# Lowering scores under the top-64 threshold and inverting the sums on GpSimd, with exponentials and output products issued a pair later

## The chip, the cores and the metric

The kernel runs on one core of one Trainium2 chip, in f32 throughout. The metric is the device time of one execution in microseconds (us).

## What is computed

The input x is (16, 256, 128): 16 sequences of 256 rows. A talking-heads attention stack of depth 2 comes first, then a linear attention and a mixture of experts that the change doesn't touch. Of the reference, this is the part that matters:

```python
dots = jnp.einsum('bhid,bhjd->bhij', q, k) * SCALE           # 16 heads, j = 32 memory keys + 256
dots = jnp.einsum('bhij,hk->bkij', dots, pre)                # heads mixed
dots = jnp.where(causal[None, None], neg, dots)
vk = jax.lax.top_k(dots, TOPK)[0][..., -1:]                  # TOPK = 64
dots = jnp.where(dots < vk, neg, dots)
attn = jax.nn.softmax(dots, axis=-1)
attn = jnp.einsum('bhij,hk->bkij', attn, post)               # heads mixed again
out = jnp.einsum('bhij,bhjd->bhid', attn, v)
...
x = a + x                                                    # then layer norm, a 128-512-128 MLP, x = f + x
```

## The kernel before

**Steps, tiles, pairs.** One layer of one sequence is a step. A hardware loop of four turns runs eight steps per turn, 32 in all; two sequences alternate, so that the MLP of one lies beside the attention of the other. A step has 32 tiles t = 0 to 31 of 8 query rows by 16 heads (128 partitions) by `width(t)` = 8(t+1)+32 keys, 40 to 288. They are worked in pairs (t, t+1) with t even, and every engine's program is written out pair by pair: what is called iteration t below is what an engine's program holds for the even number t.

**A tile's way.** The scores of all heads lie in `dots`; a DMA gathers a tile (`gathered`); TensorE mixes the heads (`pe_mix`, L546); ScalarE copies the bank to `scores(n)` (`mixed_early` for t < 12, one of XS = 6 buffers of `mixed` above; `act_copy`, L600 and L602); GpSimd adds the causal mask (`pool_mask`, L769). VectorE finds the 64 largest of each row (`dve_top`): rounds r = 0, 8, 16, ... of MAX8 into `top` and MATCH_REPLACE8 (L672 to L693). The first ten tiles are negated ("low": the 8 to 56 smallest are taken out instead) and tiles with at most 64 keys (t < 4) need no search. ScalarE takes the exponentials (`act_exp`, L607 to L614) against the row maximum `nmax`, which is known after the first round, or for low tiles from a minimum (`dve_low`, L646) that VectorE takes a step earlier. VectorE then zeroes the exponentials under the threshold and sums the rest in one SCALAR_TENSOR_TENSOR (L702) and inverts the sums of the pair (`dve_inverse`, L642). GpSimd scales the second mixing matrix by that (`pool_spost`, L774), TensorE multiplies (`pe_post`, L553; two buffers, so a tile waits for the product two tiles back), ScalarE copies to `pT` (`act_probs`, L623).

**Side work.** Everything else of a step hangs on fixed iterations by `side_plan`: on TensorE `av1` (products with v of the step before, L459) at t = 2 and 6, `wo1` (L470) at 10, the MLP's transpose (`turn_ff`, L478) and up at 14, down (L495) at 16, `av0` at 18 and 24, the transpose for the next step (`turn_qkv`, L478) and the projections q and k (L504, L505) at 20, `dots0` (L441) at 22, `dots1` at 26 and 28, `wo0` at 28, v (L513) at 30. ScalarE empties the four side banks in the same iterations. VectorE adds `wo1` to the stream and takes its statistics in pair 14 after round 24 (`ADD_WO1`), adds `down` ahead of pair 18, and adds `wo0` in pair 30 after round 40; GpSimd turns statistics into a normalised tile (`pool_norm`, L755 to L759). Tiles are mixed two iterations (four tiles) ahead of their search, and the next step's first twelve in iterations 24 to 28 (`mix_plan`).

**Two kinds of steps.** In half of the steps (s = 0, 3, 4, 7 of a turn) the next step starts a new sequence: its statistics are taken twice, `new` at iteration 18 and `qkv` at 20. In the others `qkv` comes at 18.

```python
                    for k in mixing(n // TILES, n % TILES):
                        pe_mix(pe, k)
                    if n:
                        pe_post(pe, n - 2)
                        pe_post(pe, n - 1)
                    for name, k in PLAN[n % TILES] + PLAN[n % TILES + 1]:
                        pe_side(pe, n // TILES, name, k)
```

## Time and profile before

| | |
|---|---|
| median of 3 runs | 4986.55 us (4986.09 to 4988.71) |
| the profiled execution: its time | 4985.18 us |
| its span, first to last instruction | 4983.4 us |
| mean granted TensorE clock | 0.787 |
| PE, DVE, ACT, POOL busy | 78%, 84%, 42%, 21% |

PE is TensorE, DVE VectorE, ACT ScalarE, POOL GpSimd. The loop over steps fills the span from about 58 to 3968 us; the rest belongs to the two later layers. Times inside a step are read from one step in the middle of the second turn, which starts at 1179.92 us with the first MAX8 of its pair 4 and ends at 1300.64 us with that of the next.

### The profile page before, as it was taken

What the parts mean: (1) busy time and instruction counts of PE and PEld (TensorE: products, weight loads), DVE (VectorE), ACT (ScalarE), POOL (GpSimd) and SP (SyncE); (2) the same over time, 40 slices, a digit from 0 to 9 for tenths busy, and PEclk for the clock granted to TensorE, in tenths of its full rate; (3) what the DMA queues carried; (4) which work ended last, traced back from release to release, by engine and by line L of the source; (5) the groups of instructions that cost most, each with busy time, mean ns of one, the idle gap of its engine ahead of it and who ended that gap; (6) DMA issues with size and microseconds to landing.
All of it is one profiled execution on the core that took longest, in us unless ns stands there. A gap on an engine that the chain in (4) does not pass through costs nothing. (4 is left out here: it accounts for less than half of the span.)

```text
span 4983.4 us, 86969 instructions
## 1 busy us (share of the span) xinstructions
PE 3867.0 (78%) x22038; PEld 2763.2 (55%) x22038; DVE 4170.9 (84%) x23456; ACT 2072.3 (42%) x6762; POOL 1022.9 (21%) x2760
## 2 busy tenths in 40 slices
PE   5787778777877887777777877777788758898688
PEld 3555555545555555555555555555555437765477
DVE  4999999989999999899999998999999832365522
ACT  3444444434444444444444443444444313322133
POOL 1222222222222222222222222222222121011110
PEclk8878877777788778777887786788777759877699
DMA  2111111111111111111111111111111010000000
GB/s 76 26 25 26 24 24 24 26 22 24 24 24 25 27 24 22 23 26 25 26 24 26 24 18 28 25 25 24 26 25 24 14 37 1 1 1 1 1 1 18
DMA packets 176831, 110.35 MB, mean 22 GB/s; under 512 B 74946, under 2 KB 173380, under 8 KB 176324
## 3 DMA queue, kind: packets, MB, share of 16 engines
q1 hardware_dynamic: 176324, 104.64, 11.8%
q8 instruction: 190, 3.11, 0.3%
q14 instruction: 317, 2.60, 0.2%
HBM read 16.52 MB, written 2.10 MB: 4 GB/s over the span
## 5 line engine op out<-in xcount | busy, mean ns | idle before, releaser
L684 DVE MATCH_REPLACE8 left<-top,left 128x112 f32<-128x112 f32 (+17 forms) x5408 | 1522.2, 288 | 0.0
L693 DVE MAX8 top<-left 128x8 f32<-128x112 f32 (+18 forms) x5600 | 1481.7, 304 | 3.3
L553 PE MATMUL bank<-spost,e 128*128 128x128 f32 (+15 forms) x2816 | 600.6, 352 | 355.5 <-POOL spost L774 355.5
L774 POOL TENSOR_SCALAR spost<-post,rtotal 128x128 f32<-128x128 f32 x1024 | 429.8, 430 | 1789.6 <-DVE rtotal L642 1308.9
L546 PE MATMUL bank<-gathered,pre 128*128 128x288 f32 (+30 forms) x2048 | 581.4, 406 | 212.5 <-DMA gathered<-dots 177.6
L553 PEld LDWEIGHTS bank<-spost,e 128*128 128x128 f32 (+15 forms) x2816 | 427.8, 209 | 524.4 <-POOL spost L774 410.6
L546 PEld LDWEIGHTS bank<-gathered,pre 128*128 128x128 f32 x2048 | 404.8, 236 | 364.5 <-DMA gathered<-dots 241.7
L602 ACT COPY mixed<-bank 128x136 f32<-128x136 f32 (+19 forms) x640 | 203.0, 336 | 783.3 <-PE bank L546 436.6
L623 ACT COPY pT<-bank 128x128 f32<-128x128 f32 (+11 forms) x1536 | 326.5, 262 | 291.8 <-PE bank L553 285.0
L684 DVE MATCH_VALUE_LOAD left<-top,left 128x8 f32 x5408 | 406.3, 75 | 4.4
L607 ACT ACTIVATE e<-mixed,nmax 128x136 f32<-128x136 f32 (+19 forms) x640 | 265.4, 463 | 303.8 <-DVE nmax L687 303.4
L441 PE MATMUL bank<-kT,qT 64*128 64x288 f32 (+1 forms) x2112 | 374.3, 474 | 17.2 <-ACT dots L570 16.3
L459 PE MATMUL bank<-pT,v 128*64 128x128 f32 x3136 | 341.6, 325 | 3.3 <-PEq L924 3.3
L441 PEld LDWEIGHTS bank<-kT,qT 64*128 64x128 f32 x2112 | 276.7, 230 | 94.9 <-ACT dots L570 51.3
L570 ACT COPY dots<-bank 128x288 f32<-128x288 f32 (+1 forms) x1056 | 293.1, 354 | 38.0 <-PE bank L441 31.8
L769 POOL TENSOR_TENSOR mixed<-mixed,causal 128x8 f32<-128x8 f32 x640 | 127.2, 202 | 801.7 <-ACT mixed L602 794.9
L702 DVE SCALAR_TENSOR_TENSOR e<-mixed,top,e 128x136 f32<-128x136 f32 (+19 forms) x640 | 251.4, 428 | 30.4 <-ACT e L607 29.1
L459 PE MATMUL bank<-pT_short,v 32*64 32x128 f32 x2080 | 264.8, 337 | 0.0
L459 PEld LDWEIGHTS bank<-pT,v 128*64 128x64 f32 x3136 | 192.2, 154 | 101.6 <-issue 99.8
L504 PE MATMUL bank<-xnT,wq 128*128 128x256 f32 x528 | 199.7, 467 | 27.4 <-ACT xnT L573 27.4
L1351 DVE TENSOR_SCALAR exT<-bank,eb 128x260 f32<-128x260 f32 x64 | 31.3, 490 | 198.8 <-PE bank L1244 198.8
L553 PE MATMUL bank<-spost,e_early 128*40 128x128 f32 (+11 forms) x768 | 145.0, 306 | 63.8 <-POOL spost L774 34.0
(201 smaller groups left out, 6356.3 us busy)
## 6 DMA issues: line engine op xcount, KB each, us to landing
gathered<-dots SPq DMA_DIRECT2D x32, 144.0 KB
gathered<-dots SPq DMA_DIRECT2D x32, 140.0 KB
gathered<-dots SPq DMA_DIRECT2D x32, 136.0 KB
v<-in_mem_v SPq DMA_DIRECT2D x33, 128.0 KB, 2.3
gathered<-dots SPq DMA_DIRECT2D x32, 132.0 KB
gathered<-dots SPq DMA_DIRECT2D x32, 128.0 KB
ew<-in_ew SPq DMA_DIRECT2D x16, 256.0 KB, 5.3
gathered<-dots SPq DMA_DIRECT2D x32, 124.0 KB
```

Source lines behind the costliest of these rows:

```text
L441: nc.tensor.matmul(bank[:, 0:WI[half]], qT[lo:lo + DH, h // 2, half * P:(half + 1) * P], kT[lo:lo + DH, h // 2, 0:WI[half]], start=True, s ...
L459: last = nc.tensor.matmul(side_bank[b][lo:lo + DH, c * P:(c + 1) * P], v[base(k):base(k) + m, stream, k, h * DH:(h + 1) * DH], pT[half][k] ...
L546: nc.tensor.matmul(mix_bank[k % 2][:, 0:w], pre[:, now[n // TILES], :], gathered[:, k % DR, 0:w], start=True, stop=True).then_inc(s_mix, 1)
L553: last = nc.tensor.matmul(post_bank[n % 2][base(k):base(k) + m, k * P:(k + 1) * P], powers(n)[:, j:j + m], spost[:, n % 2, :], start=True, ...
L570: act.copy(dots[half][:, n, :], bank[:, 0:WI[half]]).then_inc(free, 1)
L602: act.copy(scores(n), mix_bank[k % 2][:, 0:w]).then_inc(s_x, 1)
L607: act.activation(powers(n), scores(n), ACT.Exp, bias=column(nmax, n)).then_inc(s_e, 1)
L623: last = act.copy(pT[half][k][rows, :, at:at + ROWS], post_bank[n % 2][rows, k * P:(k + 1) * P].rearrange("p (h i) -> p h i", i=ROWS))
L684: at[n] = link(dve.match_replace(to, top[:, n % TOPS, r - 8:r], source, TAKEN))
L693: at[n] = link(dve.max(top[:, n % TOPS, r:r + 8], source))
L702: at[n] = link(dve.scalar_tensor_tensor(out=powers(n), in0=scores(n), scalar=top[:, n % TOPS, c:c + 1], in1=powers(n), op0=ALU.is_le if is ...
L774: pool.tensor_scalar(spost[:, n % 2, :], post[:, now[n // TILES], :], column(rtotal, n), 1.0, ALU.mult, ALU.mult).then_inc(s_spost, 1)
```

## The change

After it, VectorE stores no masked exponentials and inverts nothing, except that the last pair of a step (t = 30, 31) keeps its SCALAR_TENSOR_TENSOR. For a tile with more than 64 keys and t < 30 (`is_cut`: 26 tiles of a step), the last MAX8 signals `s_thr`; GpSimd makes `below` = (score < threshold) x MASKED (`pool_below`) and adds it to the scores (`pool_cut`), and the exponential runs on the lowered scores, with ScalarE's own accumulation of the sum. GpSimd inverts the sums of a pair by a power of -1 ahead of `spost`. The exponentials of pair t move from iteration t to t + 2. Up to iteration 4 TensorE, ScalarE and GpSimd do the products of the pair before as they did (`POSTS_FIRST`); after it they do them behind the iteration's side work, and on GpSimd behind cut and masks. VectorE now waits before pair t until GpSimd has lowered pair t - 4, whose slots of `top` it overwrites (TOPS = 4). XS becomes 8. `down` and the statistics for the next step move from ahead of pair 18 (and of 20) into it, after round 8.

```diff
-DR, XS, ES, TOPS = 4, 6, 4, 4
+DR, XS, ES, TOPS = 4, 8, 4, 4
...
+def is_cut(n):
+    return TOPK < width(n % TILES) and not is_last(n)
...
+def is_last(n):
+    return n % TILES >= TILES - 2
...
+def post_plan():
+    plan = {t: [t - 2, t - 1] for t in range(0, TILES, 2)}
...
-MIX_PLAN, LOW_PLAN = mix_plan(), low_plan()
+MIX_PLAN, LOW_PLAN, POST_PLAN = mix_plan(), low_plan(), post_plan()
+POSTS_FIRST = 4
 FIRST_LOWS = 6
-ADD_WO1, BRING, ADD_DOWN, KMEM, ADD_WO0 = 14, 16, 18, 18, 30
+ADD_WO1, ADD_DOWN, ADD_WO0, QKV_NEW = (14, 24), (18, 8), (30, 40), (20, 8)
+BRING, KMEM = 16, 18
...
+            def summed(eng, n):
+                if is_last(n):
+                    eng.wait_ge(s_sum, lates(n + 1))
+                else:
+                    exp_done(eng, n)
...
-                    act.wait_ge(s_r, pairs(last))
+                    summed(act, last)
...
             def act_exp(act, n):
+                if is_cut(n):
+                    act.wait_ge(s_cut, cuts(n + 1))
                 if not is_low(n):
                     act.wait_ge(s_nmax, highs(n + 2) // 2 if n % 2 == 0 else highs(n + 1) // 2)
+                    if is_cut(n):
+                        act.activation(powers(n), scores(n), ACT.Exp, bias=column(nmax, n),
+                                       accum_out=column(total, n)).then_inc(s_e, 1)
+                        return
                     act.activation(powers(n), scores(n), ACT.Exp, bias=column(nmax, n)).then_inc(s_e, 1)
                     return
                 act.wait_ge(s_low, lows(n + 1))
-                if width(n % TILES) <= TOPK:
-                    act.activation(powers(n), scores(n), ACT.Exp, bias=column(nmax, n), scale=-1.0,
-                                   accum_out=column(total, n)).then_inc(s_elow, 1)
-                else:
-                    act.activation(powers(n), scores(n), ACT.Exp, bias=column(nmax, n), scale=-1.0) \
-                       .then_inc(s_elow, 1)
+                act.activation(powers(n), scores(n), ACT.Exp, bias=column(nmax, n), scale=-1.0,
+                               accum_out=column(total, n)).then_inc(s_elow, 1)
...
-            def dve_inverse(dve, n):
-                wait(dve, s_spost, n + 2 - TILES)
-                pair = slice(n % TILES, n % TILES + 2)
-                dve.reciprocal(rtotal[:, pair], total[:, pair]).then_inc(s_r, 1)
...
+                    wait(dve, s_thr, cuts(n - 1))
+                    if n >= TOPS and is_cut(n - TOPS):
+                        dve.wait_ge(s_cut, cuts(n - TOPS + 1))
...
-                        at[n] = link(dve.max(top[:, n % TOPS, r:r + 8], source))
-                    if t == ADD_WO1 and r == 24:
+                        found = dve.max(top[:, n % TOPS, r:r + 8], source)
+                        if is_cut(n) and r + 8 > cut(n % TILES):
+                            found.then_inc(s_thr, 1)
+                        else:
+                            at[n] = link(found)
+                    if (t, r) == ADD_WO1:
                         dve_finish(dve, s)
-                    if t == ADD_WO0 and r == 40:
+                    if (t, r) == ADD_DOWN:
+                        dve_down(dve, s)
+                    dve_prepare(dve, s, (t, r))
+                    if (t, r) == ADD_WO0:
                         dve_wo(dve, s, 0, s % 2)
                 for n in picky:
+                    if is_cut(n):
+                        continue
                     c = cut(n % TILES)
                     exp_done(dve, n)
                     dve.wait_ge(s_dve, at[n])
-                    at[n] = link(dve.scalar_tensor_tensor(
+                    dve.scalar_tensor_tensor(
                         out=powers(n), in0=scores(n), scalar=top[:, n % TOPS, c:c + 1], in1=powers(n),
-                        op0=ALU.is_le if is_low(n) else ALU.is_ge, op1=ALU.mult, accum_out=column(total, n)))
-                if picky:
-                    dve.wait_ge(s_dve, at[picky[-1]])
-                else:
-                    exp_done(dve, both[1])
-                dve_inverse(dve, both[0])
+                        op0=ALU.is_ge, op1=ALU.mult, accum_out=column(total, n)).then_inc(s_sum, 1)
...
+            def pool_below(pool, n):
+                c = cut(n % TILES)
+                pool.wait_ge(s_thr, cuts(n + 1))
+                wait(pool, s_cut, cuts(n - 1))
+                pool.tensor_scalar(below[:, n % 2, 0:width(n % TILES)], scores(n), top[:, n % TOPS, c:c + 1],
+                                   -MASKED if is_low(n) else MASKED, ALU.is_gt if is_low(n) else ALU.is_lt,
+                                   ALU.mult).then_inc(s_below, 1)
+            def pool_cut(pool, n):
+                pool.wait_ge(s_below, cuts(n + 1))
+                pool.tensor_tensor(scores(n), scores(n), below[:, n % 2, 0:width(n % TILES)], ALU.add) \
+                    .then_inc(s_cut, 1)
             def pool_spost(pool, n):
-                pool.wait_ge(s_r, pairs(n))
+                if n % 2 == 0:
+                    summed(pool, n)
+                    summed(pool, n + 1)
+                    wait(pool, s_spost, n + 2 - TILES)
+                    pair = slice(n % TILES, n % TILES + 2)
+                    pool_link(pool, pool.tensor_tensor(rtotal[:, pair], total[:, pair], minus_one[:, :], ALU.pow))
...
-                        if n:
-                            pe_post(pe, n - 2)
-                            pe_post(pe, n - 1)
+                        if n % TILES <= POSTS_FIRST:
+                            for k in posting(n // TILES, n % TILES):
+                                pe_post(pe, k)
...
+                        if n % TILES > POSTS_FIRST:
+                            for k in posting(n // TILES, n % TILES):
+                                pe_post(pe, k)
...
-                        if n % TILES != EARLY:
-                            for k in mixing(n // TILES, n % TILES):
-                                act_copy(act, k)
-                        for k in lowering(n // TILES, n % TILES):
-                            act_exp(act, k)
-                        for k in (n, n + 1):
-                            if not is_low(k):
+                        s, t = n // TILES, n % TILES
+                        for k in mixing(s, t):
+                            act_copy(act, k)
+                        for k in lowering(s, t):
+                            if not is_cut(k):
                                 act_exp(act, k)
-                        if n % TILES == EARLY:
-                            for k in mixing(n // TILES, n % TILES):
-                                act_copy(act, k)
-                        late = n % TILES == FIRST_HIGH - 2
-                        for k in range(n - 4 if n % TILES == FIRST_HIGH else n - 2, n):
-                            if k >= 0 and not late:
+                        if t and is_cut(n - 2):
+                            act_exp(act, n - 2)
+                            act_exp(act, n - 1)
+                        if t == TILES - 2:
+                            act_exp(act, n)
+                            act_exp(act, n + 1)
+                        if t <= POSTS_FIRST:
+                            for k in posting(s, t):
                                 act_probs(act, k)
-                        for name, k in ACT_PLAN[n % TILES] + ACT_PLAN[n % TILES + 1]:
-                            act_side(act, n // TILES, name, k)
+                        for name, k in ACT_PLAN[t] + ACT_PLAN[t + 1]:
+                            act_side(act, s, name, k)
+                        if t > POSTS_FIRST:
+                            for k in posting(s, t):
+                                act_probs(act, k)
...
-                            n = TILES * s + t
-                            if n:
-                                pool_spost(pool, n - 2)
-                                pool_spost(pool, n - 1)
+                            done_now = [TILES * s + k for k in (t - 2, t - 1) if t and is_cut(k)]
+                            if t <= POSTS_FIRST:
+                                for n in posting(s, t):
+                                    pool_spost(pool, n)
...
+                            for n in done_now:
+                                pool_below(pool, n)
+                            for n in done_now:
+                                pool_cut(pool, n)
+                            pool_finish(pool, s, t)
+                            pool_prepare(pool, s, t)
                             for k in mixing(s, t):
                                 pool_mask(pool, k)
-                            pool_finish(pool, s, t)
-                            pool_prepare(pool, s, t)
+                            if t > POSTS_FIRST:
+                                for n in posting(s, t):
+                                    pool_spost(pool, n)
```

The order of the programs is shown at three places; L593 is `pe_post`, L586 `pe_mix`, L834 to L836 `pool_spost`, L819 and L825 `pool_below` and `pool_cut` of the changed kernel.

TensorE before, a step's end: wo0 (L470), iteration 30's mixing, products of tiles 28 and 29 (L553), then v (L513), then the products of 30, 31 and the next step's 0.

```order
L470 MATMUL bank<-wo,oT 128x128 x8
L546 MATMUL bank<-gathered,pre 128x152
L546 MATMUL bank<-gathered,pre 128x160
L553 MATMUL bank<-spost,e 128x128 x2
L553 MATMUL bank<-spost,e 8x128
L553 MATMUL bank<-spost,e 128x128 x2
L553 MATMUL bank<-spost,e 16x128
L513 MATMUL bank<-wv,xnT 128x512 x4
L513 MATMUL bank<-wv,xnT 32x512 x2
```

TensorE after, the same place, from the changed kernel.

```order
L593 MATMUL bank<-spost,e 128x128
L593 MATMUL bank<-spost,e 120x128
L593 MATMUL bank<-spost,e 128x128 x2
L586 MATMUL bank<-gathered,pre 128x152
L586 MATMUL bank<-gathered,pre 128x160
L553 MATMUL bank<-wv,xnT 128x512 x4
L553 MATMUL bank<-wv,xnT 32x512 x2
L593 MATMUL bank<-spost,e 128x128 x2
L593 MATMUL bank<-spost,e 8x128
L593 MATMUL bank<-spost,e 128x128 x2
L593 MATMUL bank<-spost,e 16x128
```

The products of tiles 28 and 29 have moved behind v (now L553), so that those of 28 to 31 and of the next step's 0 and 1 stand in one row behind it.

TensorE before, iteration 20: mixing, products of tiles 18 and 19, transpose for the next step, projections.

```order
L546 MATMUL bank<-gathered,pre 128x240
L553 MATMUL bank<-spost,e 128x128
L553 MATMUL bank<-spost,e 56x128
L553 MATMUL bank<-spost,e 128x128
L553 MATMUL bank<-spost,e 64x128
L478 MATMUL bank<-ident,xh 128x128 x2
L504 MATMUL bank<-xnT,wq 128x256
```

TensorE after, from the mixing and from the end of the projections on.

```order
L586 MATMUL bank<-gathered,pre 128x240
L518 MATMUL bank<-ident,xh 128x128 x2
L544 MATMUL bank<-xnT,wq 128x256
```

```order
L545 MATMUL bank<-xnT,wk 128x256
L593 MATMUL bank<-spost,e 128x128
L593 MATMUL bank<-spost,e 56x128
L593 MATMUL bank<-spost,e 128x128
L593 MATMUL bank<-spost,e 64x128
```

The products of 18 and 19 no longer stand ahead of the transpose, but behind the last projection.

GpSimd before, from iteration 30's masks on: the seven pairs of `spost` up to iteration 12 follow each other.

```order
L769 TENSOR_TENSOR mixed<-mixed,causal 128x8 x2
L774 TENSOR_SCALAR spost<-post,rtotal 128x128 x14
```

GpSimd after, the same place.

```order
L812 TENSOR_TENSOR mixed<-mixed,causal 128x8 x2
L834 TENSOR_TENSOR rtotal<-total,minus_one 128x2
L836 TENSOR_SCALAR spost<-post,rtotal 128x128 x2
L834 TENSOR_TENSOR rtotal<-total,minus_one 128x2
L836 TENSOR_SCALAR spost<-post,rtotal 128x128 x2
L834 TENSOR_TENSOR rtotal<-total,minus_one 128x2
L836 TENSOR_SCALAR spost<-post,rtotal 128x128 x2
L834 TENSOR_TENSOR rtotal<-total,minus_one 128x2
L836 TENSOR_SCALAR spost<-post,rtotal 128x128 x2
L819 TENSOR_SCALAR below<-mixed_early,top 128x72
L819 TENSOR_SCALAR below<-mixed_early,top 128x80
L825 TENSOR_TENSOR mixed_early<-mixed_early,below 128x72
```

The four pairs of `spost` (tiles 28 to 31, then 0 to 3 of the next step) stand ahead of the first `below` of the next step, that of tiles 4 and 5.

## Rows read from the trace of the kernel before

**Rows 1.** The page: span, and each engine's busy time (share), instructions.

```profile
span 4983.4 us, 86969 instructions
PE 3867.0 (78%) x22038; PEld 2763.2 (55%) x22038; DVE 4170.9 (84%) x23456; ACT 2072.3 (42%) x6762; POOL 1022.9 (21%) x2760
```

**Rows 2.** Busy time (count) by stretch of the step: length, engines, granted clock, DMA.

```profile
core 0: us, PE busy (x) PEld busy (x) DVE busy (x) ACT busy (x) POOL busy (x), PEclk, DMA share, GB/s
1179.92:1209.60 29.68, 20.18 (x166) 13.45 (x166) 29.20 (x219) 8.75 (x33) 6.82 (x20) 0.91 0.14 24
1209.60:1240.19 30.59, 20.04 (x101) 13.74 (x101) 29.01 (x183) 12.38 (x35) 9.40 (x23) 0.72 0.17 26
1240.19:1295.94 55.75, 50.09 (x236) 37.79 (x237) 53.48 (x283) 29.97 (x112) 9.39 (x32) 0.71 0.13 22
```

**Rows 3.** VectorE, pairs 6 and 26 ending: start, length, what, count [idle before].

```profile
1185.55 0.29 DVE L702 SCALAR_TENSOR_TENSOR e_early<-mixed_early,top,e_early 128x88 f32<-128x88 f32 x1
1186.21 0.44 DVE L672 MAX8 top<-mixed_early 128x8 f32<-128x104 f32 x2
...
1287.07 0.49 DVE L702 SCALAR_TENSOR_TENSOR e<-mixed,top,e 128x264 f32<-128x264 f32 x1 [1.39 <-ACT e L607]
1288.11 0.28 DVE L668 TENSOR_TENSOR left<-mixed 128x140 f32<-128x140 f32 x1
```

**Rows 4.** VectorE: the step's two ends, the adds of wo1 and down.

```profile
1179.92 0.38 DVE L672 MAX8 top<-mixed_early 128x8 f32<-128x72 f32 x2
...
1209.60 0.26 DVE L724 TENSOR_TENSOR z<-z,bank 128x128 f32<-128x128 f32 x1
...
1223.18 0.36 DVE L702 SCALAR_TENSOR_TENSOR e<-mixed,top,e 128x168 f32<-128x168 f32 x1
...
1225.17 0.42 DVE L729 TENSOR_TENSOR z<-z,bank 128x256 f32<-128x256 f32 x1 [1.10 <-PE bank L497]
1226.43 0.25 DVE L668 TENSOR_TENSOR left<-mixed 128x92 f32<-128x92 f32 x1
...
1300.64 0.38 DVE L672 MAX8 top<-mixed_early 128x8 f32<-128x72 f32 x2
```

**Rows 5.** TensorE in order of time: iteration 20, step's end.

```profile
1235.90 2.75 PE L553 MATMUL bank<-spost,e 128*128 128x128 f32 x8 [4.71 <-POOL spost L774]
1238.57 0.69 PE L478 MATMUL bank<-ident,xh 128*128 128x128 f32 x2
1240.19 1.19 PE L504 MATMUL bank<-xnT,wq 128*128 128x256 f32 x2 [0.93 <-ACT xnT L573]
...
1293.27 1.89 PE L553 MATMUL bank<-spost,e 128*128 128x128 f32 x12
1301.06 2.02 PE L553 MATMUL bank<-spost,e 128*128 128x128 f32 x12 [0.44 <-POOL spost L774]
```

**Rows 6.** ScalarE in order of time: iteration 30.

```profile
1293.66 1.43 ACT L614 ACTIVATE e_early<-mixed_early,nmax 128x80 f32<-128x80 f32 x5
1295.00 0.94 ACT L607 ACTIVATE e<-mixed,nmax 128x280 f32<-128x280 f32 x2
...
1297.27 2.14 ACT L587 COPY v<-bank 128x512 f32<-128x512 f32 x4
```

**Rows 7.** GpSimd by group: busy, mean ns | idle before, releasers.

```profile
L774 POOL TENSOR_SCALAR spost<-post,rtotal 128x128 f32<-128x128 f32 x1024 | 429.8, 430 | 1789.6 <-DVE rtotal L642 1308.9 <-PE bank L553 331.2 <-issue 145.7
L759 POOL TENSOR_SCALAR xh<-z,rstd,shift 128x128 f32<-128x128 f32 x132 | 103.8, 793 | 7.3
L1400 POOL TENSOR_TENSOR weigh<-put,score 128x520 f32<-128x520 f32 x64 | 67.9, 1083 | 316.5 <-DVE put L1343 316.5
L756 POOL TENSOR_TENSOR rstd<-vare,minus_half 128x2 f32<-128x2 f32 x83 | 61.0, 735 | 6.9
```

**Rows 8.** TensorE in a step of the other kind: the transpose for the next.

```profile
1478.89 0.66 PE L478 MATMUL bank<-ident,xh 128*128 128x128 f32 x2 [1.21 <-POOL xh L759]
```

More of the change, by code:

```diff
@@ L54, in highs, with cuts, lates @@
     return n - lows(n)
+def is_cut(n):
+    return TOPK < width(n % TILES) and not is_last(n)
+def cuts(n):
+    return sum(1 for i in range(TILES) if is_cut(i)) * (n // TILES) + sum(1 for i in range(n % TILES) if is_cut(i))
+def is_last(n):
+    return n % TILES >= TILES - 2
+def lates(n):
+    return 2 * (n // TILES) + max(n % TILES - (TILES - 2), 0)
 def wides(n):
     return n // TILES * (TILES - EARLY) + max(n % TILES - EARLY, 0)
-def pairs(n):
-    return n // 2 + 1
 def packed(t):
@@ L409, in stats_qkv @@
             def stats_qkv(s):
[L411 removed]
+                return QKV_NEW if (s, "new") in ln_order else ADD_DOWN
             def mixing(s, t):
```

27 lines of the change are left out of this document (16 added, 11 removed).

## The prediction

> **What bounds the kernel now.** The page comes first [rows 1]: VectorE is busy 84% of a span that holds 1015 us of later layers in which the search has no part; inside the loop the three stretches of one step give it 29.2 of 29.7 us, 29.0 of 30.6 and 53.5 of 55.8 [rows 2]. So the search paces the steps. But TensorE is close behind: in the third stretch it works 50.1 of 55.8 us at a granted clock of 0.71, that is, with 58% of the time at the lower of its two levels (1.2 of 2.4 GHz). The order of time then shows who is late for whom. VectorE waits 1.39 us for an exponential at the end of pair 26 [rows 3] and 1.10 us for `down` [rows 4]; TensorE waits 4.71 us for `spost` ahead of the products of tiles 18 and 19, behind which the next step's transpose and projections are queued [rows 5]. Two loops thus run through a step, VectorE's own and a chain over TensorE, ScalarE and GpSimd, with only a few us between them.
>
> For the chain I use three points of the step of [rows 4]: its start S = 1179.92, the add of wo1 at X = 1209.60 (S+29.7), and the next start 1300.64 (X+91.0, step 120.7). MLP, projections, `dots`, mixing and v all hang on X.
>
> **What VectorE loses.** From the first SCALAR_TENSOR_TENSOR of a pair to the next pair's first instruction it is 0.66 us at 88 and 96 keys and 1.04 at 264 and 272 [rows 3]. There are 13 such pairs in a step: 13 x 0.85 = 11.0 us, and 32 steps make 353 us. Durations on VectorE overlap, so I take distances between starts, not the sum of durations. If nothing else moved, 4985 - 353, less the small waits above, would come to about 4,615 us. The rest asks what replaces VectorE as the bound.
>
> **What GpSimd gains.** Its 26 `below` and 26 adds per step, and 16 inversions. The inversion is the power in [rows 7]: 0.74 us. For `below` the nearest row is `spost` (TENSOR_SCALAR with one column as scalar), 0.43 us at 128 columns; the other end is the normalisation with two, 0.79 us. I take `spost`, because `below` too has one column and one constant: 0.35 us at 80 columns, 0.55 at 190. For the add, the two-input row gives 1.08 us at 520 columns and so about 0.32 at 80. This is some 26 x 1.0 + 16 x 0.74 = 38 us on top of 26 per step: GpSimd does not become the bound by its load. A pair is lowered 1.5 us after its search at 80 keys, 2.4 at 190.
>
> A rule speaks against handing VectorE's work over: the Trainium skill (GPSIMD Engine Reference, section 1) has the two engines share SBUF interfaces when VectorE's instruction has two SBUF inputs. `spost` is drawn out from about 0.37 us to its mean of 0.43 in this trace, beside just such instructions; by the rule I would add some 0.1 us per pair, 1.3 us per step, which the sum below leaves out since it is not on its path.
>
> **The second part of the step, X to the next start.** (a) The products of tiles 18 and 19 no longer stand ahead of the transpose, so the 4.71 us wait goes. What is late next is ScalarE: in iteration 20 it issues the exponentials of 18 and 19 before it passes the transposed tile on, and they wait until VectorE has ended pair 18 and GpSimd has lowered it. Pair 16 ends at X+13.6 (1223.18) less two edits of 0.8, so 12.8 with only the one after X counted; pair 18 waits in its first rounds for `down`, at X+15.6 as now; from 1226.43 to its end it took 7.8 us, and after add and statistics (1.3) 5.6 remain: X+22.5. Lowering 2.4, two exponentials 0.9, an oT and an xnT copy 1.2: projections start at X+27.1 instead of X+30.6 (1240.19). That is -3.5. (b) The products of 18 and 19 now come between the projections and everything after them: 1.9 us at the upper level, 2.75 at the lower [rows 5]; +2.0. (c) In iteration 30 ScalarE has five low exponentials less (1.43) and two wide ones more (0.94) ahead of those of 30 and 31 [rows 6]: -0.5. These ended at 1295.94 = X+86.3 and now end at X+84.3. VectorE's own search would be through pair 30 at about X+81, so it waits there; with the SCALAR_TENSOR_TENSOR of 31 the next start is X+84.9 instead of X+91.0.
>
> **The first part, start to X.** Without new waits the five edits up to pair 12 (0.66 to 0.76) take 3.5 us off 29.7: 26.2. But the wait on `top` now stands ahead of pair 8: GpSimd must have lowered tiles 4 and 5, and on its queue that comes behind `spost` of 28 to 31 and 0 to 3. Each `spost` waits for the product two tiles back, and TensorE now has v ahead of all of these products. With the exponential of 31 ending at S-0.6: ScalarE's six copies of v start then (2.14 us for four [rows 6]), TensorE ends v 2.4 us later; 28 and 29 take 1.9 and 30 and 31 2.0 [rows 5], plus some 0.4 for waits; 0 and 1, whose `spost` and copies alternate with them, 1.2; `spost` of 3 1.0; lowering 4 and 5 1.6. Sum 10.5, so pair 8 starts at S+9.9 instead of S+5.0: a wait of 4.9 us. The next, ahead of pair 10, needs 6 and 7 lowered, which stands behind `spost` of 4 and 5, whose exponentials ScalarE issues behind the copy of av1: some 7.4 us after S+9.9, against 5.3 of VectorE's pair 8: 2.2 more. Pairs 12 and 14 then find their slots free. X falls at 26.2 + 7.1 = S+33.3.
>
> **Sum.** An ordinary step: 33.3 + 84.9 = 118.2 against 120.7, -2.5. In the other kind the statistics for the next step are taken after round 8 of pair 20, not ahead of it, which gives back most of (a): the transpose, now at 1478.89 [rows 8], comes about 1 us earlier instead of 3.5 and this step gains 0.3. A turn: 4 x 2.5 + 4 x 0.3 = 11, and the first of its eight steps has no products of a step before, so it has no ring wait: 7 more. Four turns: 73 us. 4985.2 - 73 = **4912 us**; the profiled execution is 1.4 us under the median, too little to matter. Hidden and costed at nothing: GpSimd's load (TensorE's chain covers it), ScalarE's extra accumulator reads (it is busy 55 us of a step), the two further `mixed` buffers.
>
> **The rivals.** Differences under 0.2% (10 us) can't be told from no change in this kernel.
>
> *VectorE stays the bound or nearly.* The chain may be shorter than I make it. It holds 50 us of TensorE at a clock of 0.71; work with fewer pauses could be granted more, and the same work at the upper level alone would take up to 16 us less, far more than the gap of 11 to VectorE's own time. The stretch after X has its pauses where the change removes one. For it: that 4.71 us wait is the longest there. Against: the clock is low again after 1240.19, where TensorE hardly pauses. Time: 4,615 us if all of it, 4,760 if half.
>
> *The ring wait is longer, and it ends slower.* Place: ahead of pairs 8 and 10, price 7.1 us per step above. Every link is a product, a `spost` or a copy in turn. If TensorE, at 0.91 in the first stretch now [rows 2], fell to the 0.72 of the next, 20.2 us of work there would grow by 5 and some 4 of it stand on the path: +128 us, 5,040. It decides from 2.3 us per step on.
>
> *The comparison is dear on GpSimd.* At the 0.79 us for 128 columns of the other TENSOR_SCALAR, lowering takes 0.7 us more over the two ring waits and 1.2 more ahead of xnT: 1.9 us x 32 = 61, which gives 4,973, hardly faster. The Trainium skill (GPSIMD Engine Reference, section 3.1) puts about 12 cycles per element on branches that depend on data; if a comparison were one, an estimate from its 1.2 GHz is 0.8 us at 80 columns and the time about 5,055. Nothing in the trace shows a comparison there.
>
> *The change takes nothing off the loop* because the wait only changes its name: that is the same as the small gain with the first-step term absent, 4,940, and lies in the first case.
>
> **How the numbers follow.** The small gain, with its own range of 4,840 to 4,970: 0.45. VectorE still nearly the bound, 4,600 to 4,840: 0.27. Longer ring waits, 4,990 to 5,080: 0.20. Dear comparison, about 4,973 and around no change: 0.08. The range of 4,720 to 5,030 leaves out about half of the second case and a quarter of the third. Faster 0.70, same 0.09, slower 0.21.
>
> **What would show it.** Right: VectorE's busy time falls by about 350 us but its idle time in the loop grows by most of that; the first TENSOR_TENSOR or MAX8 of pairs 8 and 10 shows idle time released by GpSimd's add; the last SCALAR_TENSOR_TENSOR pair waits for ScalarE's exponential; TensorE no longer waits 4.7 us before the transpose of iteration 20; v ends before the products of 28 and 29. Wrong: VectorE without idle time in front of pair 8 (then posts or v come earlier than I walk them), a granted clock well above 0.8 in the loop, or `below` at over 0.8 us on average.

## The result: slower by 1.8%

Over four runs of each kernel in alternation the changed one takes **5076.19 us** (5069.37 to 5090.77) against 4987.63 us; the ratio is 1.0183 with a 95% interval of 1.0170 to 1.0196. The forecast was 4912 us, and 5076 also lies above its range, which ended at 5030. The profiled execution took 5090.77 us for a span of 5088.7.

The page of the changed kernel, against [rows 1]:

```profile
span 5088.7 us, 89068 instructions
PE 3962.7 (78%) x22038; PEld 2820.1 (55%) x22038; DVE 3856.9 (76%) x21280; ACT 2200.1 (43%) x7594; POOL 2501.4 (49%) x4937
L834 POOL TENSOR_TENSOR rtotal<-total,minus_one 128x2 f32<-128x2 f32 x512 | 368.9, 720 | 453.4 <-ACT e L650 238.6
L819 POOL TENSOR_SCALAR below<-mixed,top 128x136 f32<-128x136 f32 (+8 forms) x576 | 562.1, 987 | 12.6 <-DVE top L732 12.1
L825 POOL TENSOR_TENSOR mixed<-mixed,below 128x136 f32<-128x136 f32 (+8 forms) x576 | 341.4, 613 | 0.0
```

VectorE gave up 314 us of work and GpSimd took on 1479, as the change says, and yet the span grew by 105. VectorE's time became waiting; its longest groups in the loop are these (us in total, times, longest; the single waits of 26.6 and 36.9 us have their like in the kernel before, 24.5 and 35.5):

```profile
DVE z L767 <- PE bank L511: 202.1, 29, 26.6
DVE top L711 <- POOL mixed_early L825: 164.8, 32, 5.8
DVE nmax L682 <- POOL mixed_early L812: 132.4, 68, 36.9
DVE left L707 <- POOL mixed_early L825: 55.6, 35, 4.5
DVE left L707 <- POOL mixed L825: 40.5, 38, 1.8
```

The step whose rows stand ahead of the prediction is the second of the second turn; here it starts at S = 1213.13. By stretches as in [rows 2] (start to X, X to the projections, projections to the end of the exponential of tile 31), with the first step of the turn and six steps in a row behind. The add of `wo1`, X, starts at 1246.16, 0.2 us ahead of the border drawn here:

```profile
core 0: us, PE busy (x) PEld busy (x) DVE busy (x) ACT busy (x) POOL busy (x), PEclk, DMA share, GB/s
1213.13:1246.35 33.22, 23.32 (x176) 15.43 (x174) 26.56 (x195) 14.64 (x55) 21.09 (x45) 0.88 0.12 21
1246.35:1277.27 30.92, 21.25 (x100) 14.04 (x101) 30.68 (x190) 12.81 (x39) 21.46 (x41) 0.67 0.17 26
1277.27:1335.28 58.01, 51.22 (x236) 37.94 (x237) 48.63 (x250) 31.30 (x122) 28.72 (x58) 0.75 0.15 25
...
1081.12:1213.13 132.01, 104.59 (x494) 73.03 (x494) 107.68 (x638) 55.71 (x208) 73.22 (x151) 0.65 0.15 24
1213.13:1950.14 737.01, 578.42 (x3073) 405.36 (x3072) 641.14 (x3809) 354.73 (x1297) 436.40 (x871) 0.76 0.14 24
```

The same two of the kernel before:

```profile
1058.23:1179.92 121.69, 101.42 (x510) 70.76 (x510) 117.51 (x707) 56.64 (x196) 28.99 (x86) 0.72 0.16 28
...
1179.92:1898.18 718.26, 561.16 (x3072) 392.99 (x3072) 699.44 (x4217) 330.47 (x1141) 159.79 (x463) 0.79 0.15 25
```

So the first step of a turn lost 10.3 us and the next six 18.8, or 3.1 each. In those six TensorE's busy time grew by 17.3 us with the same matmuls, at a clock of 0.76 where it had 0.79: it idles as long as before (158.6 us against 157.1) and works longer. Its idle time is cut up otherwise: 18 pauses of over 4 us (82 us in all) became 6 (32 us), and 14 pauses of 1.2 to 2.6 us (23 us) became 41 (85 us). The loss appears on an engine whose work the change left alone.

The shown step is the mildest of the six. It grew by 1.9 us (120.7 to 122.6), the others by 2.4 to 4.7; the last step of the turn, into the next turn, got 1.9 us shorter. The turn lost 27 us where 18 of gain were forecast.

**Where the second part of a step goes.** TensorE in order of time, from the MLP's transpose to the projections:

```profile
1250.48 0.66 PE L518 MATMUL bank<-ident,xh 128*128 128x128 f32 x2 [6.16 <-POOL xh L802]
...
1265.66 0.44 PE L499 MATMUL bank<-pT,v 128*64 128x128 f32 x4
...
1270.35 2.70 PE L593 MATMUL bank<-spost,e 128*128 128x128 f32 x8 [1.69 <-POOL spost L836]
1272.98 1.94 PE L586 MATMUL bank<-gathered,pre 128*128 128x232 f32 x4
1274.71 0.63 PE L518 MATMUL bank<-ident,xh 128*128 128x128 f32 x2
1277.28 1.19 PE L544 MATMUL bank<-xnT,wq 128*128 128x256 f32 x2 [1.93 <-ACT xnT L613]
```

The 4.71 us wait of [rows 5] is gone from in front of the transpose, but the products of tiles 16 and 17 stand ahead of a mixing and of the transpose now, and wait for `spost`. GpSimd shows why it comes so late:

```profile
1261.95 1.70 POOL L819 TENSOR_SCALAR below<-mixed,top 128x168 f32<-128x168 f32 x2
1263.62 1.05 POOL L825 TENSOR_TENSOR mixed<-mixed,below 128x168 f32<-128x168 f32 x2
...
1266.14 1.57 POOL L802 TENSOR_SCALAR xh<-z,rstd,shift 128x128 f32<-128x128 f32 x2
1267.78 1.04 POOL L428 COPY kT<-kmem 128x256 f32<-128x256 f32 x1
...
1269.93 0.72 POOL L836 TENSOR_SCALAR spost<-post,rtotal 128x128 f32<-128x128 f32 x2
1270.62 1.82 POOL L819 TENSOR_SCALAR below<-mixed,top 128x184 f32<-128x184 f32 x2
```

Lowering 16 and 17, the normalisation, the memory keys, two masks and the inversion all stand ahead of it in one queue. ScalarE then gets its two `mixed` copies only after that mixing, the exponentials of 18 and 19 behind them at 1275.21, and the copy of `xnT` behind those. From X to the projections TensorE idles 9.9 us where it idled 10.6, and spends 21.3 us on 101 matmuls where it spent 20.0 on as many. The step ends with a wait of VectorE inside pair 30, for `wo0`:

```profile
1331.52 0.29 DVE L767 TENSOR_TENSOR z<-z,bank 128x128 f32<-128x128 f32 x1 [6.74 <-PE bank L511]
```

### The profile page after: what moved, and what is told of

It reads as the page before. It is cut to its first block and busy times, and to the rows that moved or that the text cites. A ratio compares the mean times of both kernels' runs of the same rounds, so it can differ in the third digit from the quotient of the medians.

```text
span 5088.7 us, 89068 instructions
## 1 busy us (share of the span) xinstructions
PE 3962.7 (78%) x22038; PEld 2820.1 (55%) x22038; DVE 3856.9 (76%) x21280; ACT 2200.1 (43%) x7594; POOL 2501.4 (49%) x4937
## 5 line engine op out<-in xcount | busy, mean ns | idle before, releaser
L723 DVE MATCH_REPLACE8 left<-top,left 128x112 f32<-128x112 f32 (+17 forms) x5408 | 1569.4, 306 | 0.0
L732 DVE MAX8 top<-left 128x8 f32<-128x112 f32 (+18 forms) x5600 | 1532.9, 323 | 3.3
L586 PE MATMUL bank<-gathered,pre 128*128 128x288 f32 (+30 forms) x2048 | 581.7, 404 | 202.4 <-DMA gathered<-dots 185.8
L593 PE MATMUL bank<-spost,e 128*128 128x128 f32 (+15 forms) x2816 | 566.8, 336 | 83.3 <-POOL spost L836 83.2
L834 POOL TENSOR_TENSOR rtotal<-total,minus_one 128x2 f32<-128x2 f32 x512 | 368.9, 720 | 453.4 <-ACT e L650 238.6
L586 PEld LDWEIGHTS bank<-gathered,pre 128*128 128x128 f32 x2048 | 399.7, 236 | 329.6 <-DMA gathered<-dots 245.0
L819 POOL TENSOR_SCALAR below<-mixed,top 128x136 f32<-128x136 f32 (+8 forms) x576 | 562.1, 987 | 12.6 <-DVE top L732 12.1
L593 PEld LDWEIGHTS bank<-spost,e 128*128 128x128 f32 (+15 forms) x2816 | 386.0, 192 | 290.0 <-issue 147.4
L723 DVE MATCH_VALUE_LOAD left<-top,left 128x8 f32 x5408 | 503.3, 93 | 6.1
L836 POOL TENSOR_SCALAR spost<-post,rtotal 128x128 f32<-128x128 f32 x1024 | 390.2, 391 | 147.5 <-PE bank L593 99.8
L825 POOL TENSOR_TENSOR mixed<-mixed,below 128x136 f32<-128x136 f32 (+8 forms) x576 | 341.4, 613 | 0.0
L593 PE MATMUL bank<-spost,e_early 128*40 128x128 f32 (+11 forms) x768 | 168.7, 347 | 184.2 <-POOL spost L836 169.1
L510 PE MATMUL bank<-wo,oT 128*128 128x128 f32 x1040 | 218.5, 396 | 73.8 <-ACT oT L604 73.8
L650 ACT ACTIVATE e<-mixed,nmax 128x136 f32<-128x136 f32 (+8 forms) x576 | 262.0, 458 | 23.2 <-POOL mixed L825 21.8
```

Source lines behind the costliest of these rows:

```text
L586: nc.tensor.matmul(mix_bank[k % 2][:, 0:w], pre[:, now[n // TILES], :], gathered[:, k % DR, 0:w], start=True, stop=True).then_inc(s_mix, 1)
L593: last = nc.tensor.matmul(post_bank[n % 2][base(k):base(k) + m, k * P:(k + 1) * P], powers(n)[:, j:j + m], spost[:, n % 2, :], start=True, ...
L723: at[n] = link(dve.match_replace(to, top[:, n % TOPS, r - 8:r], source, TAKEN))
L732: found = dve.max(top[:, n % TOPS, r:r + 8], source)
L819: pool.tensor_scalar(below[:, n % 2, 0:width(n % TILES)], scores(n), top[:, n % TOPS, c:c + 1], -MASKED if is_low(n) else MASKED, ALU.is_g ...
L825: pool.tensor_tensor(scores(n), scores(n), below[:, n % 2, 0:width(n % TILES)], ALU.add) \
```

## The experiments

All ratios are to the kernel before, timed in the same session (4984 to 4986 us); differences in us to the changed kernel are across sessions, in which the kernel before moved by some 3 us. "Changed" is the changed kernel, "base" the kernel before.

**1. Six buffers of thresholds** (changed, `TOPS = 6`). 

> The changed kernel with six slots of top instead of four, so that the search of a pair waits for GpSimd's lowering of the pair six tiles back and not four (the setup array stack shares memory with below to make room). Chain theory: VectorE's waits ahead of pairs 8 and 10 (165 and 56 us in all) go, but GpSimd's queue is as it was, and its normalisation in iteration 14 starts behind the lowering of tiles 12 and 13, at the earliest 1.9 us sooner per step: -60 us, about 5015. Ring theory, the wait on the slots is itself the loss: 5 + 2 us per step come back, -220 us, about 4855. No effect at all (within 10 us) would say that GpSimd's queue alone sets the step.

Measured: 5078.02 us, 1.0178 [1.0161, 1.0195], no gain. The waits on `top` and `left` are gone, pair 8 starts at S+5.3, but VectorE waits most of the time out at two other places. Its longest waits, and the six steps as above:

```profile
DVE z L767 <- PE bank L511: 232.5, 32, 25.5
...
DVE z L772 <- PE bank L537: 177.0, 33, 14.9
```

```profile
1208.64:1944.71 736.07, 597.70 (x3073) 416.52 (x3072) 644.61 (x3811) 355.53 (x1297) 434.50 (x871) 0.74 0.14 24
```

TensorE's idle time fell from 158.6 to 138.4 us and its busy time rose from 578.4 to 597.7. What the removed waits gave, a clock of 0.74 for 0.76 took. By itself the ring of thresholds is no limit. The expectation took this outcome as a sign that GpSimd's queue alone sets the step; experiment 2 speaks against that.

**2. A multiplication in place of the comparison** (changed; leaves the threshold out, so all keys stay in the softmax).

```diff
-     -MASKED if is_low(n) else MASKED, ALU.is_gt if is_low(n) else ALU.is_lt, ALU.mult)
+     0.0, ALU.mult, ALU.mult)
```

> The changed kernel with the comparison in below replaced by a product with the same column and with 0 (this leaves out the threshold: nothing is lowered). Price theory, the comparison is what makes below 0.87 us on average where 0.45 was expected: below falls to about 0.37 + 1.7 ns per column and the time to what was predicted, about 4912 (-166 us). Chain theory: the price counts only where the queue is on the path, five pairs in the first 32 us of a step (0.35 us each) and the pair ahead of iteration 18's normalisation (0.6), and some at the exponentials: -3 us per step, about 4980. If below keeps its price, the comparison is innocent and the form of the instruction costs it: no change.

Measured: 5071.16 us, 1.0166 [1.0149, 1.0183]. `below` fell from 987 to 460 ns on average, some 300 us of GpSimd's time in the `mixed` tiles, and the kernel gained 5 us, less than can be told from nothing. None of the three expected times came. The price of the comparison alone isn't the cause; what it costs once other limits are gone was not run.

**3. and 4. Two parts of the change alone**: base with only the inversion on GpSimd; base with only `down` and the statistics inside pairs 18 and 20.

> The kernel before with nothing changed but the inversion of the sums, which GpSimd does by a power of -1 ahead of spost. VectorE theory: it is the bound before, each RECIPROCAL takes 0.11 us from start to start, 512 of them: -56 us, about 4932. Chain theory against it: 0.7 us more ahead of each pair of products lands before the transpose of iteration 20, which follows the products of 18 and 19 in TensorE's queue, and gives back half: about 4960. Slower than before would say that the chain, not VectorE, already sets the kernel before.

> The kernel before with nothing changed but the place of the add of down and of the statistics for the next step: inside pair 18 (and 20) after round 8. VectorE theory: its wait of 1.1 us per step for down goes, -35 us, about 4953. Chain theory: in the half of the steps that start a sequence the transpose comes 2.9 us later, which shows as longer waits for exponentials at pairs 26 to 30; gain and loss come out even, 4975 to 4990.

Measured: 4940.13 us, 0.9914 [0.9897, 0.9930], between its two theories; and 4977.62 us, 0.9980 [0.9971, 0.9990], as the chain theory had it.

**5. Both of these** (base). 

> The kernel before with two parts of the change, the inversion on GpSimd and the additions inside pairs 18 and 20. If the two add up, as the single runs gave them (-45 and -8 us): 4925 to 4940 us, ratio 0.990. If the additions only filled a wait that the inversion also removes: 4940 to 4950.

Measured: 4913.35 us, 0.9856 [0.9840, 0.9873]: 71 us, more than the 45 and 8 apart and more than either expectation. The forecast had put the whole change here, at 4912.

**6. The late order of products alone**: kernel 5 and TensorE's products and ScalarE's copies behind the side work from iteration 6 on, masking still on VectorE. 

> The same as the kernel with inversion and additions, and TensorE's output products and ScalarE's copies of them behind the side work of the iteration from iteration 6 on, as in the changed kernel; masking stays on VectorE, so the exponentials stand in their old iteration. Theory (the masking on GpSimd, a pair later, feeds the loop; the order alone costs little): within 20 us of the kernel with inversion and additions, 4920 to 4960. Rival (the place of the products is what costs): 4990 to 5040.

Measured: 4955.86 us, 0.9942 [0.9925, 0.9958]: 42 us dearer than kernel 5, where the theory allowed 20, though its range in us holds the time. The ladder is now: inversion and adds -71, late order +42, masking on GpSimd with its exponentials a pair later +120 (4956 to 5076). That last rung holds more than the masking: GpSimd's `spost` behind masks and normalisation, VectorE's wait for a free slot of `top`, ScalarE's order of exponentials and copies, and XS from 6 to 8 (see 9).

**7. Products ahead again** (changed, only TensorE's and ScalarE's order as before). 

> The changed kernel with the output products of TensorE and their copies on ScalarE ahead of the side work again, in all iterations; thresholds, masking and inversion stay on GpSimd. Theory (a loop over the queues of TensorE, ScalarE and GpSimd sets the step, and the late masking feeds it): the exponentials of a pair still come only in the next iteration, behind the masking, so TensorE now waits for them ahead of the side work instead of behind it: 5100 to 5200 us, slower than the changed kernel. Rival (the order of products and side work is what costs): about 4980, as before. Rival (VectorE's own queue sets the step): 5076, unchanged.

Measured: 6251.44 us, 1.2542 [1.2521, 1.2563]. The direction was that of the theory, the loss of 1175 us against the changed kernel nearly ten times the most it allowed (124). TensorE's and VectorE's longest waits:

```profile
PE bank L593 <- POOL spost L836: 1248.1, 388, 5.8
```

```profile
DVE z L772 <- PE bank L537: 517.8, 33, 16.6
DVE z L767 <- PE bank L511: 335.6, 33, 26.7
```

With masking on GpSimd and its exponentials a pair later, the late order is a must in this kernel: products ahead of the side work hold up what stands behind them in TensorE's queue for one `spost`.

**8. The normalisation behind `spost` in GpSimd's iteration 18** (changed). 

> The changed kernel with one thing moved: in GpSimd's iteration 18 the normalisation and the copy of the memory keys stand behind the causal masks, the inversion and the scaled weights of pair 16, not ahead of them. Theory (GpSimd's queue makes TensorE wait 1.7 us per step ahead of the transpose): 1.7 to 2.3 us per step less, 32 steps, so 5000 to 5020 us; the projections start at 62 instead of 64.1 us of the step. Rival (the price of the work on GpSimd or VectorE's queue sets the step, or the normalisation is late in its turn): 5065 to 5090, no change.

Measured: 5140.32 us, 1.0314 [1.0297, 1.0331]. A clear miss, in the wrong direction. The step shown above, in this kernel (S = 1226.81):

```profile
1279.47 0.70 PE L499 MATMUL bank<-pT,v 128*64 128x128 f32 x4
...
1284.46 2.70 PE L593 MATMUL bank<-spost,e 128*128 128x128 f32 x8
...
1291.38 1.19 PE L544 MATMUL bank<-xnT,wq 128*128 128x256 f32 x2 [1.93 <-ACT xnT L613]
```

The 1.69 us wait is gone as expected, and the projections start at S+64.6 all the same. The `av0` matmuls in front (eight such groups of four) take 0.70 us each where they took 0.44, the lower level of the clock instead of the upper: 5.0 us for 3.0. This made the clock the suspect. It does not explain the 64 us: this step grew by only 0.5 us, and 9 of the 10 us that the second turn lost lie in its first, fourth and fifth step, where the next step starts a new sequence and two normalisations are taken. Why they lose there was not followed up.

**9. Matmuls in TensorE's waits.** Identity times identity into a bank whose content is not needed any more, issued just ahead of an instruction that is known to wait; once in the changed kernel (39 per step) and once in kernel 5 (28 per step). The two semaphores ahead of a mixing or a product are waited for in the other order, so that these matmuls fit between; what has to be done before what stays. With them kernel 5 with the eight `mixed` buffers.

```diff
+            def pe_fill(bank, at):
+                for _ in range(FILL_AT.get(at, 0)):
+                    nc.tensor.matmul(bank[:, 0:P], ident[:, :], ident[:, :], start=True, stop=True)
...
                 bank, full = acquire(pe, s, (name, 0))
+                pe_fill(bank, kind)
                 pe.wait_ge(s_norm, norms(s, kind))
```

> The changed kernel with such matmuls in its own waits (5 ahead of tile 6, 4 ahead of the output projection, 5 ahead of tile 10, 12 ahead of the transpose behind the feed-forward norm, 2, 3, 3, 4 and 1 elsewhere). Theory: the loss of the changed kernel lies half in the clock (TensorE's own time per step grew by 3 us while its waits stayed 26 us), so 4900 to 5020 us and a mean clock above 0.82 where it was 0.766. Rival (late masks and weights on GpSimd alone): 5070 to 5120 us.

> The kernel with inversion and additions, and matmuls of the identity with itself put into TensorE's longest waits (8 ahead of the products of tile 12, 6 ahead of the transpose behind the feed-forward norm, 8 ahead of the products of tile 16, 4 ahead of one mixing, 1 and 1 elsewhere; what they write is overwritten or never read). Theory (the granted clock falls behind TensorE's waits and so sets the step; in the kernel with inversion and additions it stood at the lower level for about 48 of 115 us of a step): more of the step at 2.4 GHz, mean clock above 0.85 where it was 0.792, and 3 to 10 us per step less: 4600 to 4820 us. Rival (the clock does not follow the waits, and the extra matmuls only stand in TensorE's queue): 4920 to 5000 us, clock 0.79 or below.

> The kernel with inversion and additions, with the ring of mixed scores of eight buffers, as the changed kernel has it, where six stood. If the ring is no bound while masking is on VectorE: 4905 to 4920 us, as with six. If the mixing runs ahead better (TensorE and the DMA of gathered scores earlier): 4880 to 4900.

Measured: the changed kernel 5015.42 us, 1.0067 [1.0050, 1.0083], mean clock 0.844; kernel 5 with extra matmuls 4911.74 us, 0.9848 [0.9832, 0.9865], clock 0.822; with eight buffers 4911.43 us, 0.9851 [0.9835, 0.9868]. The clock rose in both. The changed kernel gained 61 us, as expected, where its loss was 91; kernel 5, where VectorE is busy 97.5% of six steps (682 of 700 us), gained nothing, outside both of its expected ranges. The kernel before was not run with such matmuls; that it would gain nothing either is argued from VectorE's share, 97.4% (699 of 718 us), not shown. XS is worth nothing in kernel 5. Six steps of the changed kernel so filled, and the extra matmuls of it alone:

```profile
1190.09:1909.98 719.89, 594.87 (x3541) 434.81 (x3540) 637.50 (x3809) 355.91 (x1297) 441.26 (x871) 0.86 0.15 25
```

```profile
1190.09:1909.98 719.89, 68.45 (x468) 62.27 (x468) 0.86 0.15 25
```

Without the extra 68.5 us TensorE's own work is 526.4 us, where it was 578.4: 8.7 us less per step, of which 2.9 us reach the step.

**10. `wo0` ahead of the second half of `dots1`**, alone and in three combinations with what came before.

```diff
+    plan[28].append(("wo0", 0))
     for h in range(H):
         plan[26 + h // 8 * 2].append(("dots1", h))
-    plan[28].append(("wo0", 0))
```

> The changed kernel with the output projection wo0 emitted ahead of the second eight score products of iteration 28, not behind them (TensorE; the order of the banks follows). Theory (VectorE loses 202 us in 29 waits for wo0 inside pair 30, and that pair's end sets the start of the next step): the wait goes, pair 30 takes 10.3 instead of 15.9 us, 4 to 5.6 us per step: 4900 to 4960 us. Rival (the in-order queues of TensorE and ScalarE set the step and VectorE only waits elsewhere): wait moves to the next step's first pairs, 5050 to 5080.

> The same with the matmuls in TensorE's waits as well (5015 us without wo0 ahead). Theory: the two causes add up, 4830 to 4900 us, below the kernel with inversion and additions (4912). Rival: 4990 to 5020, as without wo0 ahead.

> The same with six threshold buffers instead of four, so that VectorE does not wait 5 us per step for GpSimd's masking. If VectorE's queue is the bound by then: up to 5 us per step less, 4700 to 4800 us. If TensorE's and GpSimd's queues still set the step, as when six buffers stood alone: no more than 10 us from the kernel with four.

> The changed kernel with wo0 ahead and six threshold buffers, no extra matmuls. If the limits act one behind another (the clock is in front of the ring): 5010 to 5050 us, little below the 5050 with wo0 ahead alone. If wo0 alone hid the ring: about 130 us below that, 4920.

Together with experiments 1 and 9, all on the changed kernel (us, and change against its 5076):

| | as it is | six thresholds | `wo0` ahead | both |
|---|---|---|---|---|
| no extra matmuls | 5076 | 5078 (+2) | 5050 (-26) | 5045 (-32) |
| extra matmuls | 5015 (-61) | not run | 4947 (-129) | **4815 (-261)** |

The ratios: `wo0` ahead 1.0127 [1.0110, 1.0144], with six thresholds 1.0117 [1.0100, 1.0134], with extra matmuls 0.9921 [0.9905, 0.9938], with both 0.9658 [0.9642, 0.9674]. `wo0` ahead alone gave 26 us where 116 to 176 were expected: VectorE's wait for `wo0` fell from 202 to 50 us, but a wait of 107 us for ScalarE's exponential (32 times, at the end of pair 30) came in its place. With extra matmuls it missed its range too, by 47 us, and with thresholds besides by 15; with thresholds alone it lies inside. The last beats both kernels by 3.4% and 5.1%. Its six steps and what VectorE still waits for:

```profile
1141.49:1817.08 675.59, 575.39 (x3540) 419.91 (x3540) 636.25 (x3809) 356.16 (x1297) 439.35 (x871) 0.89 0.16 26
```

```profile
DVE nmax L694 <- POOL mixed_early L824: 144.9, 63, 35.8
DVE e L762 <- ACT e L665: 96.9, 32, 4.1
DVE z L784 <- PE bank L546: 77.7, 33, 10.3
...
DVE z L779 <- PE bank L518: 34.0, 12, 26.7
```

VectorE is busy 94% of the step again. The same edit, six thresholds for four, was worth nothing (+2) on the changed kernel, 5 us behind `wo0` ahead, and 132 us behind `wo0` ahead and extra matmuls.

**11. Masking on VectorE with the rest of the last kernel** (kernel 6, eight buffers, `wo0` ahead, extra matmuls at the same places). 

> The late order of products, inversion on GpSimd, additions inside the pairs, wo0 ahead and the same extra matmuls, with the threshold masking and its sums on VectorE as in the kernel before. If moving the masking is what pays once the limits are open: 4890 to 4930 us, about 100 above the kernel with masking on GpSimd (4815), VectorE with few waits. If the matmuls and the order alone paid: 4810 to 4840.

Measured: 5099.96 us, 1.0224 [1.0207, 1.0241], outside both expectations. It doesn't settle what it was made for, since a new wait came up in it, TensorE's second longest:

```profile
PE bank L457 <- DVE z L740: 289.2, 32, 16.8
```

A product of `dots1` needs the side bank that `wo0` filled, and VectorE, later in its step here, empties it only in pair 30. So the worth of masking on GpSimd, with the other limits open, is not shown. The nearest comparison, kernel 5 with extra matmuls in its own waits (4912) against 4815, differs in the order of products and of `wo0` as well.

## Why the prediction was wrong

*What VectorE loses* was right in size: forecast 353 us, measured 314 on the page, where durations overlap. *First part of the step*: right. Forecast pair 8 at S+9.9 and X at S+33.3, measured 10.2 and 33.0; the two waits on GpSimd's lowering are where the walk put them, 5.1 and 1.3 us for 4.9 and 2.2. *The price on GpSimd* was too low by its choice of row: `below` takes on average 539 ns at 72 columns, 711 at 128, 917 at 184 and 1194 at 272, against my 0.55 at 190 and the dear rival's 0.79 at 128. Its mean over all widths, 0.88 us, is one of the signs that I had named for being wrong; experiment 2 shows that this price alone cost 5 us at most.

**Step (a) failed.** It put the projections at X+27.1, and they start at X+31.1, later than before (30.6). These 4.0 us are most of what this step missed by: 118.2 us were forecast and 122.6 came. It followed the pair that moves, 18, and that part holds: VectorE ends it at X+21.7 (forecast 22.5). It did not walk the pair before it: products 16 and 17 still stand ahead of the mixing and the transpose, `spost` for them now stands behind GpSimd's lowering and normalisation, so that 18 and 19 are lowered only at X+27.4 (24.9), and ScalarE's copies of that mixing stand ahead of the exponentials of 18 and 19, which start at X+29.1. The stall of 4.71 us became one of 1.69 us ahead of products, one of 1.93 (0.93 before) ahead of the projections, and others earlier in the stretch; what idle time was saved, 0.7 us, the slower clock took with 1.2 us more for as many matmuls.

**The walk had no term for `wo0`.** It let VectorE wait at the end of pair 30 for the exponential of 31. VectorE stops inside the pair instead, at X+78.6, for 6.74 us, until `wo0` is there behind the second half of `dots1`; the exponential is done when it is needed. Only with `wo0` ahead does the forecast wait appear, 107 us in all. In (b) I read a row of 12 matmuls as the price of 8 at the upper level; the 8 take 1.5 us here, so the 2.0 was a little high.

**The term for the first step of a turn failed too**, in sign: -7 was forecast, +10.3 came. That is 18 of the 45 us by which the second turn misses its forecast; 24 lie in its four ordinary steps, where (a) counts in full. I took the first step to have no ring wait since no products of a step before stand in it. It has the wait: pair 8 starts at 1092.07, S+11.0, after

```profile
1092.07 0.45 DVE L711 MAX8 top<-mixed_early 128x8 f32<-128x104 f32 x2 [5.82 <-POOL mixed_early L825]
```

because the masks of the four last mixed tiles stand ahead in GpSimd's queue, and the next wait (4.54 us ahead of pair 10) because ScalarE's exponentials wait out `av1` on TensorE, at 6.8 us a half instead of 3.9. From 1081.12 to 1119.50 the granted clock is 0.50 throughout; in the kernel before it is 0.59 in the first 38 us of the same step.

**The clock was in the wrong place.** I named it twice: as the reason that it could go faster, by pauses being removed, and as a slower rival, by the first stretch falling to 0.72. The first stretch still had 0.88 (0.91 before). It fell in the second (0.72 to 0.67) and in a turn's first step (0.72 to 0.65), and rose in the third (0.71 to 0.75). The change did not remove pauses but spread them, as counted above: a few of over 4 us became many of 1.2 to 2.6. Experiment 9 shows what the clock is worth in this kernel, 61 us, by giving some of it back without any change to the dependencies; that these 61 are part of the loss, and no gain that the kernel before would make too, rests on kernel 5. The rival *the wait only changes its name* was close to what happened, but I priced it as a gain (4940), because I let the stall shrink in every case. The one gain that showed alone came from the smallest part, the inversion: 45 us, 71 with the adds. That kernel 5 lies at the forecast 4912 is chance: it has neither the masking on GpSimd nor the late order. I had priced it only as one share of the 0.66 to 1.04 us at the end of a pair; but it is the link that released `spost`, and before the change GpSimd waited 1309 us in total for `rtotal` of VectorE.

What is shown: the worth of the limits in the order in which the table takes them away, which depends on that order. What stays open: why the masking rung costs 120 us rather than less (it bundles several changes; clock, `wo0` and thresholds together give back more than that), and what masking on VectorE would give with the best order for it.

The Trainium skill (GPSIMD Engine Reference, section 3.1) has about 2.6 cycles per element for a two-input operation, an estimate of 2.2 ns per column; the trace agrees, with adds of `below` at 2.1 (336 ns at 72 columns, 572 at 184). The same section has about 12 cycles per element for data-dependent branching; the comparison does not behave like one here: it rises by 3.3 ns per column, an estimate of 4 cycles at that section's 1.2 GHz.

## What to carry to other kernels

When several in-order queues form a loop, a wait that is removed alone may give nothing and the same edit may give 130 us once the limits around it are gone; so try limits together, above all when each alone gives zero. For a product that is moved behind side work, walk the pair before it and the one after it through every queue, not the moved one alone. And TensorE that waited often in short pieces paid twice here, in idle time and in clock: compare its busy time for the same matmuls before calling it unchanged.

## What the runs showed of the hardware

The granted clock can stay low where no pause is long. In the first step of a turn, TensorE was busy 28.3 of 38.4 us with pauses of up to 2.5 us, and stayed at 1.2 GHz all through; 39 extra matmuls per step, 11.4 us of busy time, cut its own work by 8.7 us. The Trainium skill (TensorE: Matmul & The Clock Gate, Part 1) has it that the throttled state is the default and activity releases it; the runs with extra matmuls agree, at 0.844 for 0.766. A higher clock alone makes no faster kernel: experiment 11 has 0.826 where the kernel before has 0.787, and is 2.2% slower, with 289 us of TensorE's time in its new wait.

A power on two columns costs GpSimd 0.72 us, as much as two `spost` of 128 columns; how that grows with the columns no run here shows.

A `spost` takes longer while VectorE works on two inputs. In the kernel before, 556 of the 1024 ran beside a TENSOR_TENSOR of VectorE and took 474 ns on average, up to 694; the 432 beside neither that nor a SCALAR_TENSOR_TENSOR took 375. In kernel 5, where the inversion on GpSimd makes them start later, only 2 of them meet a TENSOR_TENSOR, and the mean of all is 375 instead of 430.
